# Repeating the combine weights of a mixture-of-experts layer over rows: by DRAM and GpSimd in place of a TensorE selection matmul

**Profiler page.** How to read it: one execution, slowest core, us unless ns; L and a number is a source line. 1 busy time by engine, 2 the same in 40 slices (tenths; PEclk the granted TensorE clock), 3 DMA queues, 4 the chain that set the end, 5 groups by cost and what they waited for, 6 DMA issues and landing times.

```text
span 1640.4 us, 19137 instructions
## 1 busy us (share of the span) xinstructions
PE 1236.2 (75%) x6144; PEld 587.8 (36%) x6144; DVE 1140.7 (70%) x2575; ACT 705.4 (43%) x1560; POOL 606.1 (37%) x778
## 2 busy tenths in 40 slices
PE   3603996798888767656657777898989898989873
PEld 1201454454554422323222232344434343343221
DVE  4989646655555579989895886587877787788032
ACT  2443683145444420122222056564566456655741
POOL 4413671011212248685763012115331532153244
PEclk9755996999999969878785588999999999999996
DMA  3000100000000000002023400203020202000010
GB/s 99 0 0 1 49 23 1 25 2 1 1 1 0 1 10 0 1 11 42 15 42 55 68 1 1 57 1 48 1 34 3 45 1 34 4 1 1 4 39 13
DMA packets 23440, 30.13 MB, mean 18 GB/s; under 512 B 2927, under 2 KB 16111, under 8 KB 23055
## 3 DMA queue, kind: packets, MB, share of 16 engines
q1 hardware_dynamic: 20750, 26.99, 8.7%
q10 hardware_dynamic: 2592, 1.93, 0.4%
HBM read 22.50 MB, written 6.42 MB: 18 GB/s over the span
## 4 chain that ended last, share of the span: by engine, by line
PE 41%; DVE 32%; POOL 10%; ACT 8%; issue 7%; DMA 1%; ACTq 0%; DVEq 0%; POOLq 0%
PE PS L587 8%; DVE SS L1096 6%; PE PS L542 5%; PE PS L570 5%; PE PS L363 3%; DVE RB L1013 3%; PE PS L366 3%; DVE RB L1014 3%; PE PS L632 3%; DVE st L677 3%; PE PS L379 2%; POOL rs L1529 2%; PE PS L256 2%; ACT RB L1462 2%; DVE PS L1002 2%
## 5 line engine op out<-in xcount | busy, mean ns | idle before, releaser
L1462 ACT ACTIVATE RB<-PS 128x512 f32<-128x512 f32 (+3 forms) x768 | 326.2, 497 | 287.3 <-PE PS L570 286.3
L1096 DVE TENSOR_REDUCE SS<-PS 128x1 f32<-128x512 f32 (+3 forms) x768 | 374.5, 549 | 75.4 <-PE PS L545 63.6
L542 PE MATMUL PS<-B 96*128 96x512 bf16 (+3 forms) x768 | 258.5, 356 | 51.1 <-DVE B L1139 21.3
L570 PE MATMUL PS<-B 96*128 96x512 bf16 (+3 forms) x768 | 235.8, 334 | 29.8 <-ACT RB L1462 28.7
L1671 POOL TENSOR_SCALAR_AFFINE_SELECT RB<-RB 128x512 f32<-128x512 f32 x128 | 81.2, 635 | 430.0 <-ACT RB L1462 429.9
L587 PE MATMUL PS<-RB,B 128*32 128x512 f32 (+3 forms) x1536 | 169.6, 514 | 8.1 <-ACT RB L1469 7.8
L1527 POOL TENSOR_SCALAR rs<-mv 128x4 f32<-128x4 f32 (+1 forms) x68 | 22.9, 337 | 339.8 <-DVE mv L681 338.2
L542 PEld LDWEIGHTS PS<-B 96*128 96x128 bf16 x768 | 77.3, 101 | 158.9 <-DVE SS L1096 83.3
L447 PE MATMUL PS<-RB,w_hspread 128*128 128x512 f32 x128 | 83.1, 786 | 60.8 <-POOL RB L1627 51.1
L545 PE MATMUL PS<-w_msk,w_identb 128*128 128x128 bf16 x512 | 119.2, 235 | 0.0
L941 DVE TENSOR_TENSOR RB<-RB,PS 128x512 f32<-128x512 f32 x64 | 43.8, 685 | 106.2 <-ACT RB L1341 60.5
(11 more groups left out here) (236 smaller groups left out, 2128.5 us busy)
## 6 DMA issues: line engine op xcount, KB each, us to landing
B<-scrQ SPq DMA_DIRECT2D x72, 128.0 KB
scrQ<-B SPq DMA_DIRECT2D x6, 384.0 KB, 2.6
B<-scrK SPq DMA_DIRECT2D x36, 64.0 KB
X<-in_x SPq DMA_DIRECT2D x8, 256.0 KB, 8.3
out_dram<-X SPq DMA_DIRECT2D x8, 256.0 KB, 3.5
B<-in_w SPq DMA_DIRECT2D x3, 576.0 KB, 4.8
B<-in_zeros SPq DMA_DIRECT2D x9, 128.0 KB
B<-in_rope SPq DMA_DIRECT2D x1, 1024.0 KB, 4.8
```

Source lines behind the costliest of these rows:

```text
L542: ins = pe.matmul(p[:, 0:w], qs[u % 3][:, h, 128 * i:128 * i + 128], keys_of(u, h)[:, 512 * c:512 * c + w], start=True, stop=not diagonal)
L570: pe.matmul(p[:, 0:w], keys_of(u, 4 * kl + z)[:, 128 * kt:128 * kt + 128], qs[u % 3][:, 4 * kl + z, 512 * qc + off:512 * qc + 512], start= ...
L1096: dve.tensor_reduce(MX[:, u % 2, i, h, c:c + 1], bank(bank_of["first", u, n])[:, 0:first_width(i, c)], AX, ALU.max).then_inc(s["mx1"], 1)
L1462: act.activation(RB[:, 4 * (step % 3) + z, 0:w], bank(bank_of["score", step, z])[:, 0:w], ACT.Exp).then_inc(s["ex2"], 1)
```

**Old kernel.**

| | before |
|---|---|
| median of three runs | 1644.6 us (1639.68 to 1644.72) |
| the profiled execution's own time | 1642.31 us |
| its span in the trace | 1640.4 us |
| TensorE busy, of the span | 1236.2 us, 75% |
| VectorE | 1140.7 us, 70% |
| ScalarE | 705.4 us, 43% |
| GpSimd | 606.1 us, 37% |
| mean TensorE clock granted | 0.871 |

**Computes.**

```python
weights, idx = _gate(x, w_gate)                                   # grouped top-k, 4 of 16 experts
combine = (one_hot(idx, E) * weights[..., None]).sum(1)           # [tokens, 16], mostly zeros
g = silu(einsum('th,efh->tef', x, w1_e))                          # E = 16 experts, F = 64 channels each
u = einsum('th,efh->tef', x, w3_e)
routed = einsum('tef,ehf,te->th', g * u, w2_e, combine)
shared = silu(x @ w1_s.T) * (x @ w3_s.T) @ w2_s.T                 # 2 * 64 channels
x = x + layernorm(routed + shared)
```

**Patch.**

- The weights are kept in float32. `route` ends with their product; the three bf16 parts, their cleared buffer and `sel` are gone. TensorE turns them (float32) and VectorE copies 16 x 512 into `CT`, in 8 groups.
- SyncE stores `CT` to DRAM in two halves of 128 KB and, for each of the 64 expert steps, reads two rows of 512 tokens back, each repeated over 64 partitions (2 transfers of 128 KB), into a ring of four buffers `CW`; the fifth load waits until the first buffer has been used.
- The selection matmul is gone. VectorE multiplies SiLU by the second projection; GpSimd multiplies by the weights, out of SBUF.
- The two projections have two banks each (0 to 3, exchanged every step), and the head's matmuls share banks 4 and 5 where they had 1, 4 and 5.
- The output matmul of step n is issued in step n + 3 where it was n + 2, and the head and the layer norm lie one step later.

```diff
+        scrW = nc.dram_tensor("scrW", [16, T], F32, kind="Internal").ap()
...
+        CT = B[2][0:16, 0:4096]
+        CW = [B[5][:, 512 * i:512 * i + 512] for i in range(4)]
...
-        HEAD_AT = [max(16, 9 * g + 12) for g in range(NG)]
+        HEAD_AT = [max(16, 9 * g + 13) for g in range(NG)]
...
             def gate_up_m(n):
                 g, j = divmod(n, 9)
-                p = room(2)
-                pe.matmul(p, w1[:, j, :], cf(XF, g), start=True, stop=True).then_inc(s["g_m"], 1)
-                banks.lend(2, s["si_m"], n + 1)
-                p = room(3)
-                pe.matmul(p, w3[:, j, :], cf(XF, g), start=True, stop=True).then_inc(s["u_m"], 1)
-                banks.lend(3, s["b_m"], gates_done(n) + 1)
-                if j < 8:
-                    pe.wait_ge(s["cf_n"], g + 1)
-                    p = room(0)
-                    pe.matmul(p, sel[:, j, :], CFb[:, 512 * g:512 * g + 512], start=True, stop=True).then_inc(s["c_m"], 1)
-                    banks.lend(0, s["b_m"], gates_done(n) + 2)
+                i = 2 * (n % 2)
+                pe.matmul(room(i), w1[:, j, :], cf(XF, g), start=True, stop=True).then_inc(s["g_m"], 1)
+                banks.lend(i, s["si_m"], n + 1)
+                i = 3 - 2 * (n % 2)
+                pe.matmul(room(i), w3[:, j, :], cf(XF, g), start=True, stop=True).then_inc(s["u_m"], 1)
+                banks.lend(i, s["a_m"], n + 1)
...
             def next_d():
                 dbank[0] += 1
-                return (1, 4, 5)[dbank[0] % 3]
+                return 4 + dbank[0] % 2
...
             for step in range(MOE_STEPS):
-                if 0 <= step - 2 < 9 * NG:
-                    out_m(step - 2)
+                if 0 <= step - 3 < 9 * NG:
+                    out_m(step - 3)
...
             def gated_m(n):                       # VectorE
                 g, j = divmod(n, 9)
-                a, b = row(3 + j % 2), row(5 + n % 3)
                 dve.wait_ge(s["si_m"], n + 1)
                 dve.wait_ge(s["u_m"], n + 1)
-                if j < 8:
-                    dve.tensor_tensor(a, row(n % 3), bank(3), ALU.mult).then_inc(s["b_m"], 1)
-                    dve.wait_ge(s["b_m"], gates_done(n) + 1)
-                    dve.wait_ge(s["c_m"], 8 * g + j + 1)
-                if n >= 3:
+                if j == 8:
                     dve.wait_ge(s["o_m"], n - 2)
-                if j < 8:
-                    dve.tensor_tensor(b, a, bank(0), ALU.mult).then_inc(s["b_m"], 1)
+                    to = row(5 + n % 3)
                 else:
-                    dve.tensor_tensor(b, row(n % 3), bank(3), ALU.mult).then_inc(s["b_m"], 1)
+                    if 8 * g + j >= 2:
+                        dve.wait_ge(s["b_m"], 8 * g + j - 1)
+                    to = row(3 + j % 2)
+                dve.tensor_tensor(to, row(n % 3), bank(3 - 2 * (n % 2)), ALU.mult).then_inc(s["a_m"], 1)
...
+            def gated_m(n):                       # GpSimd
+                g, j = divmod(n, 9)
+                if j < 8:
+                    m = 8 * g + j
+                    pool.wait_ge(s["a_m"], n + 1)
+                    pool.wait_ge(s_w[m % 4], 32 * (m // 4 + 1))
+                    if n >= 3:
+                        pool.wait_ge(s["o_m"], n - 2)
+                    pool.tensor_tensor(row(5 + n % 3), row(3 + j % 2), CW[m % 4], ALU.mult).then_inc(s["b_m"], 1)
...
+            def weights_out(r):                   # SyncE
+                sp.wait_ge(s["cf_n"], 4 * r + 4)
+                sp.dma_start(scrW[:, 2048 * r:2048 * r + 2048], CT[:, 2048 * r:2048 * r + 2048]).then_inc(s["so_m"], 16)
+                sp.wait_ge(s["so_m"], 16 * (r + 1))
+
+            weights_out(0)
+            for m in range(64):
+                g, j = divmod(m, 8)
+                if m == 24:
+                    weights_out(1)
+                if m >= 4:
+                    sp.wait_ge(s["b_m"], m - 3)
+                for h in range(2):
+                    sp.dma_start(CW[m % 4][64 * h:64 * h + 64, :],
+                                 scrW[2 * j + h:2 * j + h + 1, 512 * g:512 * g + 512].to_broadcast([64, 512])).then_inc(
+                                     s_w[m % 4], 16)
```

More of the change, by code:

```diff
@@ L46 @@
 xa_a hf_a xxx_a pj_a kvr_a d_a ex_a s_a ln_a bb_a aa0
-e0_b th_b d_b ex_b y_b yt_b xa1_b hf_b xxx_b kc_b rl_b sqa_b sqp_b vv_b y2_b yt2_b xa2_b c3
+e0_b th_b d_b ex_b y_b yt_b xa1_b hf_b xxx_b kc_b rl_b sqa_b sqp_b vv_b y2_b yt2_b xa2_b
 xf_n lg_n sc_n cut_n ct_n cf_n
-g_m u_m c_m si_m b_m o_m
+g_m u_m si_m a_m b_m so_m o_m
 xb_d xf_d pj_d t_d rot_d er_d ft_d beta_d gate_d
@@ L71, in build @@
         s_q = [ctx.enter_context(nc.semaphore(f"queries_{i}")) for i in range(3)]
+        s_w = [ctx.enter_context(nc.semaphore(f"weights_{i}")) for i in range(4)]
         def sb(name, shape, dt=F32):
@@ L152, in build @@
         T8 = SS[:, 3584:3840].rearrange("p (i e) -> p i e", e=8)
-        C3 = B[5][:, 2048:3584].bitcast(BF).rearrange("p (i a e) -> p i a e", a=3, e=32)
-        CFb = B[5][0:96, 0:2048].bitcast(BF)
+        CT = B[2][0:16, 0:4096]
+        CW = [B[5][:, 512 * i:512 * i + 512] for i in range(4)]
         w1, w3, w2 = [B[4][:, 1152 * i:1152 * i + 1152].rearrange("p (j c) -> p j c", c=128) for i in range(3)]
-        sel = B[4][0:96, 3456:3968].bitcast(BF).rearrange("p (j c) -> p j c", c=128)
         QD, KD = 1, 2
@@ L214, in late_slices @@
             return [step // 3 + 1] if step % 3 == 0 and step // 3 + 1 < PASS_SLICES else []
-        def gates_done(n):
-            return 17 * (n // 9) + 2 * (n % 9)
-        HEAD_AT = [max(16, 9 * g + 12) for g in range(NG)]
+        HEAD_AT = [max(16, 9 * g + 13) for g in range(NG)]
         HEAD_SLICES = 14
@@ L344, in cut_n @@
                 pe.wait_ge(s["cut_n"], g // 4 + 1)
-                pb = room(0).bitcast(BF)
+                i = 4 if g >= 4 else 0
+                p = room(i)
                 for j in range(4):
-                    ins = pe.transpose(quarter(pb[0:96, :], j), C3[:, 4 * g + j, :, :].rearrange("p a e -> p (a e)"),
-                                       identb[:, :])
+                    ins = pe.transpose(quarter(p[0:16, :], j), small[1][:, 4 * g + j, :], ident[:, :])
                 ins.then_inc(s["ct_n"], 1)
-                banks.lend(0, s["cf_n"], g + 1)
+                banks.lend(i, s["cf_n"], g + 1)
+                bank_of["cut", g] = i
             for step in range(NG + 15):
@@ L361, in gate_up_m @@
                 g, j = divmod(n, 9)
-                p = room(2)
-                pe.matmul(p, w1[:, j, :], cf(XF, g), start=True, stop=True).then_inc(s["g_m"], 1)
-                banks.lend(2, s["si_m"], n + 1)
-                p = room(3)
-                pe.matmul(p, w3[:, j, :], cf(XF, g), start=True, stop=True).then_inc(s["u_m"], 1)
-                banks.lend(3, s["b_m"], gates_done(n) + 1)
-                if j < 8:
-                    pe.wait_ge(s["cf_n"], g + 1)
-                    p = room(0)
-                    pe.matmul(p, sel[:, j, :], CFb[:, 512 * g:512 * g + 512], start=True, stop=True).then_inc(s["c_m"], 1)
-                    banks.lend(0, s["b_m"], gates_done(n) + 2)
+                i = 2 * (n % 2)
[4 more added lines that the diff above has]
+                banks.lend(i, s["a_m"], n + 1)
             def out_m(n):
                 g, j = divmod(n, 9)
-                pe.wait_ge(s["b_m"], gates_done(n) + (2 if j < 8 else 1))
+                if j < 8:
+                    pe.wait_ge(s["b_m"], 8 * g + j + 1)
+                else:
+                    pe.wait_ge(s["a_m"], n + 1)
                 p = room(6 + g % 2) if j == 0 else bank(6 + g % 2)
@@ L410, in head_d @@
                     bank_of["pj_d", g, k - 7] = i
-            pe.wait_ge(s["w_wm"], 64)
+            pe.wait_ge(s["w_wm"], 48)
             for step in range(MOE_STEPS):
-                if 0 <= step - 2 < 9 * NG:
-                    out_m(step - 2)
+                if 0 <= step - 3 < 9 * NG:
+                    out_m(step - 3)
                 if 11 <= step < 15:
@@ L515, in tensor_program @@
             pe.wait_ge(s["t_d"], 32)
-            pe.wait_ge(s["b_m"], gates_done(72))
+            pe.wait_ge(s["a_m"], 72)
             pe.wait_ge(s["nx"], 16)
@@ L902, in route @@
                 own.wait()
[L903 to L912, removed]
+                dve.tensor_tensor(sm[1], sm[2], sv[:, 2, sl, 0:1].to_broadcast([128, 16, 16]),
+                                  ALU.mult).then_inc(s["cut_n"], 1)
                 yield
@@ L916, in spread_n @@
                 dve.wait_ge(s["ct_n"], g + 1)
-                dve.tensor_copy(CFb[:, 512 * g:512 * g + 512],
-                                bank(0).bitcast(BF)[0:96, 0:512]).then_inc(s["cf_n"], 1)
+                dve.tensor_copy(CT[:, 512 * g:512 * g + 512], bank(bank_of["cut", g])[0:16, :]).then_inc(s["cf_n"], 1)
             routes = [route(0), route(1)]
@@ L972, in head_d @@
                     w = (k - 9) // 2
+                    dve.wait_ge(s["so_m"], 32)
```

(34 more changed lines are left out.)

**Effect.** Run time went down by 2.3%.

| | before | after |
|---|---|---|
| median | 1644.66 us (1639.68 to 1649.76) | 1606.87 us (1601.71 to 1612.57) |
| span of the profiled execution | 1640.4 us | 1600.2 us |
| first projection of the expert layer to its last output | 269.4 to 563.6 us | 270.8 to 524.1 us |
| first projection to the first scan of the next stage | 325.8 us | 285.3 us |
| TensorE busy inside the layer, granted clock there | 258.0 us, 0.95 | 235.3 us, 0.98 |

The ratio is 0.9772, 95% interval 0.9746 to 0.9798: 38 us faster by the medians. The profiled spans differ by 40.2 us, and the stretch from the layer's first projection to the next stage's first scan by 40.5; what lies ahead of it is 1.5 us longer and what lies behind it 1.1 us shorter.

What follows compares the result with a forecast made beforehand. TensorE was taken to bound the expert layer, by its work and by waiting. 14 us of matmul plus about 34 of 47 us of waits, less 4 us at start and end, gave 44 us: 1601 us, range 1588 to 1619.

Steps and rivals of the forecast that it cites:

- what the later outputs are for: Expert layer: issuing the outputs a step later was to leave time for GpSimd; no separate gain was given.
- what the selection matmul was worth: Expert layer on TensorE: taking out 64 selection matmuls of 0.22 us each was to save 14 us.
- 48 us forecast for it: Expert layer: 14 us of matmul removed plus about 34 us of waits removed, before 4 us at start and end.
- the second bank covers most of each wait: TensorE's first projection: running a step further, 2.6 to 3.5 us, covers most of each SiLU wait, up to 3.7 us.
- 247 us of TensorE's work and 47 of waits: Expert layer before, 294 us: 202 us of expert steps plus eight heads of 5.6 us make 247; the other 47 are waits.
- 34 us to waits that go away: TensorE in the expert layer: about 34 of the 47 us of waits were to disappear.
- 1.27 us for the multiply: GpSimd's multiply by the weights: 1.27 us, as its add of the same shape; eight take 10 us per group.
- The rival: Expert layer loads: repeated reads land at 5 us a step, 64 steps take 320 us, about 1670 us; slower given 0.05.
- VectorE did get lighter: Expert layer: VectorE was to get lighter with the multiply by the weights on GpSimd; no size was given.
- 4 us were forecast: Start and end of the expert layer: a net loss of 4 us, with the later head costing about 2 at the end.
- not 5: Layer start: a store and a load ahead of the first multiply cost about 5 us, partly hidden by routing and projections.
- The shorter routing: Ahead of the expert layer: routing shorter by some 2 us was to hide part of the store and load.

**Why the time was forecast well and two steps of it were not.**

The forecast was 1601 us, in a range of 1588 to 1619; the kernel took 1606.9 us, against 1644.7 before. It was right in direction and close in size, and two steps of its account don't hold: what the later outputs are for, and what the selection matmul was worth. That the total came so near is in part luck, since the 14 us put on the matmul can't be found in the finished kernel, and the layer gained 44 of the 48 us forecast for it all the same. (The difference of two of the runs below is uncertain by some 6 to 9 us.)

**Main cause.** TensorE may run further ahead of the engines behind it, and this is worth 32 of the 38 us. Its program is in order, and before the change it stood at the one bank of the first projection until SiLU had read it, while ScalarE was at a table load of 1.28 us, the head's exponentials or a layer norm: its weight loads waited 40.4 us for SiLU in the layer, 18 times. The change gives the projections a second bank and puts the outputs a step later. It takes both to get the whole gain: with both taken back the changed kernel took 1639.2 us, with the second banks alone 1641.9 us, with the third step alone (one bank per projection) 1626.3 us, and with both 1606.9 us. In the kernel before, the third step alone gave 3 us (1643.1 us beside 1646.4 us). The rest of the change (the repeated weights by DRAM, the multiply on GpSimd, no selection matmul, the head on two banks) gave 7 us without the two (1639.2 beside 1646.4 us). With both in place the waits for SiLU are 15.5 us and the outputs' waits 20.9 us.

**Where the outputs stand.** The forecast held that the second bank covers most of each wait and that the later outputs merely leave time for GpSimd. That step failed. The second banks without the later outputs gave nothing. The outputs of step n - 2 stand in TensorE's program ahead of the projections of step n and need the end of the whole chain of SiLU and two multiplies, so in that order they stop TensorE before it can use the second bank: with the outputs two steps later, second banks in place, its loads waited 68.6 us for the product, 40 times, and all but 5 us of the gain over the kernel before was gone (1647.2 us beside it; the ratio is 0.9960, 0.9936 to 0.9983). It isn't GpSimd alone that asks for the third step: with the multiply on VectorE, the outputs two steps later still cost 25 us (1605.1 to 1630.2 us).

**The selection matmul.** Its removal stood in the sum as 14 us, 64 times 0.22 us. That term failed. With a matmul of the same size put back in each expert step the changed kernel took 1606.2 us, as much as without (1606.9), and the intervals leave at most some 5 us for it; TensorE's busy time in the layer rose by 7.9 us and its idle time fell by 7.3. In the order of the kernel before it wasn't taken out alone; with all the rest of the change, its costs included, 7 us were gained there. At 235 us busy of 253 TensorE still waits often, and short work that eats into a later wait costs next to nothing. What the old selection also held was a bank: the second banks lie where the selection and a head's bank lay. Whether another division of the eight banks would have done with the selection kept wasn't tried.

**The waits.** The sum split the layer's 294 us into 247 us of TensorE's work and 47 of waits, and gave 34 us to waits that go away. The split counted all eight heads of the next block (six projections and a turn each), but only six heads' projections (72 of 96 instructions) and seven turns lie ahead of the layer's last output, so at the same pitches it is 236 us of work and 58 of waits and slow clock. Counted in the same way the changed kernel has 222 and 31. Busy time of TensorE in the layer fell by 22.7 us and idle time by 18.2 us (from 36.3 to 18.1). If 14.1 us of the busy time are the selection's (64 times 0.22 us), 8.6 us are left for the same work done in less time, which goes with the clock: granted were 0.95 before and 0.98 after in the layer, and 1.00 from 330 us to its end, where no wait of TensorE's loads was over 2.5 us. After an idle time of 2.05 us the kernel before took 1.83 us for a pair of projection instructions (granted clock 0.54 from 427.2 to 430.5 us, 1.00 from 415 to 427.2), and the changed kernel with the outputs two steps later 1.9 us after one of 3.52 us (0.52 from 394.3 to 400.0 us), where 1.02 is usual: that is the clock at 1.2 GHz and not 2.4. The Trainium skill, in "TensorE: Matmul & The Clock Gate", Part 1, says that the throttled state is the default and activity releases it; these pairs agree. So such a wait on TensorE was dearer than its length, and idle time and clock together gave 27 us over the layer with its longer end, or 30 us without the end, where 34 were forecast. This divides TensorE's time and not the causes: with the matmul put back the layer was only 0.7 us longer (254.0 against 253.4 us), the work coming out of waits.

**GpSimd's time and the loads.** The forecast took 1.27 us for the multiply from an add of the same shape; the median is 1.27 us. The rival, that the repeated rows land at 5 us a step and hold the layer up, didn't come: 128 KB landed in 3.0 us, and after the start nothing waited for them. VectorE did get lighter (161.5 to 134.2 us busy in the layer), but that isn't where the gain comes from: with the multiply put back on VectorE (157.7 us busy) the time was 1605.1 us.

**Start and end.** 4 us were forecast and 4.4 us came, by another way at the start. From the store of the weights to GpSimd's first multiply it took 6.7 us, not 5, and the projections made meanwhile hid nearly all of it from TensorE, which stood idle for 0.28 us at the first product. The shorter routing, put at 2 us, gave nothing in the end: the turns begin 1.9 us earlier, but a float32 turn with its copy comes every 1.9 us, where a bf16 one came every 1.2, so the first projection begins 1.5 us later. From the start of the last first-projection to the last output it is 6.3 us and was 3.4.

**Sum by terms.** Between the first and the last first-projection the kernel gained 43.8 us (290.8 to 247.0 us), against 48 forecast; less 4.4 us at start and end that is 39 us, of the 40 by which the profiled executions differ. The medians differ by 38. So the sum claimed 4 us too much inside the layer, and the other 2 of the 6 us missed lie between the profiled executions and the medians.

**What to carry to other kernels.**

Where an in-order engine feeds a chain of others and takes its results back, two distances limit its run-ahead: how many buffers it may fill, and how many steps later it asks for the result. Raise both together, and test them as a pair: here the second banks alone gave nothing, the later outputs alone 3 us in one kernel and 13 in the other, and both together 32. And before work is priced by its duration, look at whether the engine waits in the same stretch: 14 us of matmul added to an engine that idles for 18 cost nothing that could be told. Last, count which work lies inside the stretch: two heads' projections counted too many made the waits look 11 us smaller than they were.

**What the runs showed of the hardware beyond that.**

Some of VectorE's operations out of SBUF got longer beside GpSimd's multiplies, and those that read PSUM did not. Groups of VectorE from 400 to 500 us (name, shape, count | busy us, mean ns); the kernel before:

```profile
L966 DVE TENSOR_TENSOR RB<-PS,B 128x512 f32<-128x512 f32 x10 | 6.8, 677 | 1.3 <-PE PS L403 1.3
L970 DVE TENSOR_TENSOR RB<-RB 128x512 f32<-128x512 f32 x5 | 3.5, 693 | 0.2
L981 DVE TENSOR_SCALAR B<-B 128x512 f32<-128x512 f32 x3 | 1.3, 427 | 0.1
```

The changed kernel, the same three operations, and then the clip of another tile and the statistics of a layer norm out of SBUF:

```profile
L952 DVE TENSOR_TENSOR RB<-PS,B 128x512 f32<-128x512 f32 x12 | 8.1, 675 | 0.0
L956 DVE TENSOR_TENSOR RB<-RB 128x512 f32<-128x512 f32 x6 | 7.6, 1259 | 0.2
L968 DVE TENSOR_SCALAR B<-B 128x512 f32<-128x512 f32 x3 | 4.1, 1375 | 0.1
L968 DVE TENSOR_SCALAR SS<-SS 128x512 f32<-128x512 f32 x3 | 1.3, 426 | 0.1
L675 DVE BATCH_NORM_STATS2 st<-X 128x6 f32<-128x128 f32 x12 | 2.6, 278 | 0.0
```

and the changed kernel with the multiply on VectorE:

```profile
L961 DVE TENSOR_TENSOR RB<-RB 128x512 f32<-128x512 f32 x6 | 4.2, 692 | 0.2
L973 DVE TENSOR_SCALAR B<-B 128x512 f32<-128x512 f32 x3 | 1.3, 427 | 0.1
```

The multiply with one input in PSUM stays at 0.68 us, the add out of SBUF goes from 0.69 to 1.26, and one clip from 0.43 to 1.38; with GpSimd's multiplies gone both are back at 0.69 and 0.43. The other clip, which doesn't fall beside a multiply (from 422.72 us, between those of 420.08 and 423.77 us, for one), and the statistics keep their length. In time order the operation that started second is the one that waits:

```profile
403.33 1.27 POOL L1602 TENSOR_TENSOR RB<-RB,B 128x512 f32<-128x512 f32 x1 [2.89 <-DVE RB L935]
...
403.88 1.26 DVE L956 TENSOR_TENSOR RB<-RB 128x512 f32<-128x512 f32 x1
```

VectorE's add starts 0.55 us into GpSimd's multiply, which ends at 404.60, and ends 0.54 us after it, where such an add takes 0.69 us alone: next to nothing of it was done beside the multiply. The other way round, GpSimd's multiply of 417.52 us starts 0.16 us into a VectorE operation out of SBUF (L961, from 417.36 us) and takes 1.65 us in place of 1.27. The Trainium skill, in "SBUF — State Buffer", section "Who interferes with whom", says that a VectorE instruction with two SBUF inputs, or one in a 2-port mode, contends with a GpSimd instruction that reads SBUF, that the later one is blocked and not slowed, and that one with at most one SBUF input outside those modes isn't touched. The traces agree on all three, with the numbers above; that the clip runs in a 2-port mode no row here shows. The forecast had left this out. In this kernel the times show no cost of it: it took 1606.9 us with the contention and 1605.1 us without, though in the second VectorE makes the multiply as well, and VectorE is busy for 134 of the layer's 253 us even with it.
